# Summing squares over the partitions: a matmul with ones in place of GpSimd's all-partition sum

**Profiler page.** The page is one execution under the profiler, slowest core; times in us unless marked ns, Lnnn a source line. Parts: engine busy times, 40 slices in busy tenths (PEclk is TensorE's granted clock), DMA queues, the critical chain, the costliest instruction groups (busy, mean ns, idle before and its releaser), DMA issues.

```text
span 521.4 us, 8763 instructions
## 1 busy us (share of the span) xinstructions
PE 416.4 (80%) x2369; PEld 281.8 (54%) x2370; DVE 240.9 (46%) x486; ACT 190.1 (36%) x296; POOL 177.7 (34%) x325
## 2 busy tenths in 40 slices
PE   3689937937815511599999999999999999999991
PEld 3244623623512301267767776777777777777660
DVE  4567946946934649833323333333333332333330
ACT  2437648746735550042322232223322232223220
POOL 3231251051042003724433443434443443344321
PEclk9999978969965855599999999999999999999996
DMA  9990101101101228002112221121212211221200
GB/s 312 423 409 2 40 2 40 41 1 40 42 1 40 80 95 349 20 22 41 21 32 38 35 36 26 30 40 31 30 30 40 40 26 30 40 40 25 34 10 0
DMA packets 16223, 34.38 MB, mean 66 GB/s; under 512 B 2736, under 2 KB 13232, under 8 KB 14992
## 3 DMA queue, kind: packets, MB, share of 16 engines
q1 hardware_dynamic: 8288, 24.22, 12.1%
q0 software_dynamic: 7488, 9.32, 11.0%
q10 hardware_dynamic: 432, 0.66, 0.4%
HBM read 25.79 MB, written 9.31 MB: 67 GB/s over the span
## 4 chain that ended last, share of the span: by engine, by line
PE 66%; issue 11%; DVE 7%; ACT 7%; POOL 4%; DMA 2%; SPq 1%; POOLq 0%; ACTq 0%; DVEq 0%
PE psum L1215 27%; PE psum L1234 16%; PE psum L1226 6%; PE psum L1237 5%; PE psum L1068 3%; ACT gu L644 2%; DVE gu L811 2%; PE psum L1200 2%; DMA wo_s<-in_wo 2%; PE psum L1096 1%; PE psum L1053 1%; POOL newton L342 1%; ACT gu L653 1%; DVE mx L771 1%; DVE region_a L775 1%
## 5 line engine op out<-in xcount | busy, mean ns | idle before, releaser
L1215 PE MATMUL psum<-gu,region_b 128*128 x936 | 148.9, 317 | 1.3 <-DVE region_b L857 1.3
L1215 PEld LDWEIGHTS psum<-gu,region_b 128*128 128x128 f16 x936 | 92.6, 99 | 48.1 <-issue 1.9
L518 POOL DMA_INDIRECT out<-region_b,s_cur x39 | 62.4, 1600 | 143.1 <-DVE region_b L980 86.9
L971 DVE SCALAR_TENSOR_TENSOR region_b<-psum,inv_tile,region_b 128x352 f32<-128x352 f32 x78 | 45.4, 584 | 103.0 <-PE psum L1215 101.1
L1234 PE MATMUL psum<-region_a,region_b 128*128 x390 | 90.7, 380 | 0.8 <-ACT region_b L713 0.8
L1234 PEld LDWEIGHTS psum<-region_a,region_b 128*128 128x128 f32 x390 | 71.1, 190 | 9.1 <-issue 1.0
L713 ACT ACTIVATE region_b<-psum 128x512 f32<-128x512 f32 x39 | 23.3, 598 | 124.8 <-PE psum L1226 124.8
L980 DVE TENSOR_SCALAR region_b<-psum,w_slot 128x256 f32<-128x256 f32 x39 | 18.9, 484 | 81.9 <-PE psum L1237 81.9
L707 ACT ACTIVATE region_b<-psum,inv_tile 128x352 f32<-128x352 f32 x78 | 43.2, 555 | 28.9 <-PE psum L1215 28.9
L501 POOL DMA_INDIRECT region_b<-z_rows,g_cur x39 | 42.1, 1079 | 33.9 <-POOL g_cur L498 32.8
L1068 PE MATMUL psum<-region_a 128*128 128x512 f32 x64 | 36.9, 661 | 8.3 <-DVE region_a L775 6.8
(11 more groups left out here) (167 smaller groups left out, 468.0 us busy)
## 6 DMA issues: line engine op xcount, KB each, us to landing
gu<-in_w_gu SPq DMA_DIRECT2D x8, 1408.0 KB, 19.8
region_a<-in_w_dn SPq DMA_DIRECT2D x1, 5120.0 KB, 15.5
region_b<-in_x SPq DMA_DIRECT2D x4, 512.0 KB, 6.6
out<-region_b SPq DMA_DIRECT2D x4, 512.0 KB, 3.0
z_rows<-z_s SPq DMA_DIRECT2D x4, 512.0 KB, 2.9
region_b<-z_rows,g_cur POOLq DMA_INDIRECT x39, 2.9
out<-region_b,s_cur POOLq DMA_INDIRECT x39, 3.8
region_a<-in_w_dn_last SPq DMA_DIRECT2D x1, 512.0 KB, 17.1
```

Of the source, the lines that this page charges most:

```text
L518: pool.indirect_dma_start(out=out, out_offset=bass.IndirectOffsetOnAxis(ap=s_cur[:, s:s + 1], axis=0), in_=y_out[:, s], in_offset=None, bo ...
L971: dve.scalar_tensor_tensor(hid[:, c * CW:(c + 1) * CW], pg[:, 2 + c, 0:CW], inv_tile[:, bass.ds(t, 1)], gate[:, c * CW:(c + 1) * CW], ALU. ...
L1215: last = pe.matmul(pg[:, c, 0:CW], z[:, k], gu[:, bass.ds(e, 1), part, k, c * CW:(c + 1) * CW] .rearrange("p o n -> p (o n)"), start=(k == ...
```

**Timings so far.**

- time, median of 3 runs: 523.82 us (522.68 to 525.3)
- span of the profiled execution: 521.4 us
- attention and split of the weights: about 0 to 192 us
- routing: about 192 to 214 us
- experts: about 214 to 521 us
- busy: TensorE, VectorE, ScalarE, GpSimd: 80%, 46%, 36%, 34%

**Task.**

```python
x = x + xattn(layernorm(x), ctx, ctx, wq, wk, wv, wo, mask)   # 2 x 1024 tokens, D=256, 16 heads, 64 keys
x = x + ffn(layernorm(x), w_router, w_gate, w_up, w_down)

def ffn(x, w_router, w_gate, w_up, w_down):                   # 8 experts, I=704
    probs = softmax(einsum('th,eh->te', xf, w_router))
    topw, topi = top_k(probs, 2); topw = topw / sum(topw)
    combine = einsum('tk,tke->te', topw, one_hot(topi))
    gate = silu(einsum('th,eih->eti', xf, w_gate))
    up = einsum('th,eih->eti', xf, w_up)
    down = einsum('eti,ehi->eth', gate * up, w_down)
    return einsum('eth,te->th', down, combine)
```

**Modification.** The squares of each expert get a column of their own in `wsq`. TensorE multiplies a 128x128 matrix of ones with two columns, which leaves the sum over the partitions in every partition of a PSUM bank that the transposes also use; VectorE copies the two columns to `wsq_all`, and GpSimd goes on from there as before. The matmul stands behind the output projection of the group, the copy behind the residual add and its statistics; two later users of the PSUM bank wait for the copy.

```diff
+        ones = sb("ones", [P, P])
-        wsq = sb("wsq", [P, 2])
-        wsq_all = sb("wsq_all", [P, 2])
+        wsq = sb("wsq", [P, E])
+        wsq_all = sb("wsq_all", [P, E])
...
+            const(pool.memset(ones[:], 1.0))
...
             def scales(g):
-                pool.wait_ge(wsq_ready, 2 * g + 2)
-                pool.partition_all_reduce(wsq_all[:], wsq[:], P, bass.bass_isa.ReduceOp.add)\
-                    .then_inc(wsq_whole, 1)
                 pool.wait_ge(wsq_whole, g + 1)
                 base = g * 6
-                s2, we = wsq_all[:], wexp[:, 2 * g:2 * g + 2]
+                s2, we = wsq_all[:, 2 * g:2 * g + 2], wexp[:, 2 * g:2 * g + 2]
...
                 if g:
-                    act.wait_ge(wsq_whole, g)
                     act.wait_ge(lo_done, 2 * g)
                 act.activation(gu_part(2 * g, i).bitcast(BF16), gu_raw(e), ACT.Square,
-                               accum_out=wsq[:, i:i + 1]).then_inc(wsq_ready, 1)
+                               accum_out=wsq[:, e:e + 1]).then_inc(wsq_ready, 1)
...
+            def move_squares(g):
+                dve.wait_ge(wsq_summed, g + 1)
+                dve.tensor_copy(wsq_all[:, 2 * g:2 * g + 2], ps_n[:, 0:2]).then_inc(wsq_whole, 1)
...
                 add_x(g - 1)
+                move_squares(g - 1)
                 shift(g, 3)
...
             add_x(G - 1)
+            move_squares(G - 1)
             roots(dve, G - 1, 1)
...
                     if g:
                         pe.wait_ge(l_ready, min(g, G - 2))
+                        pe.wait_ge(wsq_whole, g)
...
+            def sum_squares(g):
+                pe.wait_ge(wsq_ready, 2 * g + 2)
+                pe.matmul(ps_n[:, 0:2], ones[:], wsq[:, 2 * g:2 * g + 2], start=True, stop=True)\
+                    .then_inc(wsq_summed, 1)
...
             def turn_z_rows(g):
                 pe.wait_ge(z_ready, (g + 1) * GT)
+                pe.wait_ge(wsq_whole, g + 1 if g < G - 2 else G)
...
                 project(g - 1)
+                sum_squares(g - 1)
                 turn_p(g, 1)
...
             project(G - 1)
+            sum_squares(G - 1)
             turn_z_rows(G - 2)
```

More of the change, by code:

```diff
@@ L64 @@
 FIRST = 1
-CONST_A, CONST_B = 7, 19
+CONST_A, CONST_B = 8, 20
 LO_UNIT = 4096.0
@@ L262, in block_kernel @@
         wsq_ready = sem("wsq_ready")
+        wsq_summed = sem("wsq_summed")
         wsq_whole = sem("wsq_whole")
@@ L818, in move_logits @@
                                 ps_n[:, 0:P].rearrange("p (j e) -> p j e", e=EP)[:, :, 0:E]).then_inc(l_ready, 1)
+            @of_group
+            def move_squares(g):
+                dve.wait_ge(wsq_summed, g + 1)
+                dve.tensor_copy(wsq_all[:, 2 * g:2 * g + 2], ps_n[:, 0:2]).then_inc(wsq_whole, 1)
             for g in range(-2, G):
```

**Effect.** The kernel now needs 4.1% less time.

The changed kernel took 502.62 us (502.33 to 503.28) against 524.31 us of the kernel before (522.68 to 525.3), medians of four runs each, a ratio of 0.9588 with a 95% interval of 0.9565 to 0.961. The span of the profiled execution fell from 521.4 to 500.7 us.

A forecast was written before the change was run, and what follows sets the result against it. The prediction took a chain crossing all engines in the attention stage as the bound. Three groups' 15.7 us and the last group's 2.8 us make 18.5 us; with 2 us from TensorE's clock it forecast 503.5 us, between 498 and 509 us.

The forecast's parts named there:

- The bound: Attention stage: a chain crossing all engines in order, not one engine's work; ScalarE's four waits for the scale total 33.3 us.
- The two gaps: GpSimd around the reduction: 5.75 us idle ahead of it and 7.53 us behind it; the change takes both away.
- Three groups at 5.2 us each: First three token groups: first scale step at 64.2 us in group 0, 5.2 us earlier; about 15.7 us for three.
- The last group, 2.8 us: Last token group: TensorE and VectorE stop in order for squares; high half starts near 183.1 us, not 185.92 us.
- TensorE's clock, 2 us: TensorE: shorter idle stretches keep its clock up more often, as in transposes after the wait; estimated 2 us in all.
- The way to a slower kernel: GpSimd's gaps stay before scale steps; TensorE and VectorE stops cost 0.6 us in three groups, 2.6 us last: 528 us; slower 0.03.

**Why the prediction was right.**

The kernel became faster because GpSimd's all-partition sum has idle time on both sides, a passage in and a passage out, and this stood between the squares of the expert weights and the scale that ScalarE was waiting for. The sum itself takes 0.41 us; in the first group GpSimd stood idle for 5.75 us ahead of it and for 7.53 us behind it. The passage out was the larger part: of the 37.79 us that the old kernel took from the squares to the first scale step, in four groups together, 29.16 us were the passage out and 7.01 us the time from the squares to the start of the sum. The new kernel took 13.63 us in all. When the sum was put back at its place, with a result that nobody read and the matmul still feeding the scales, the time rose from 502.62 us to 524.27 us, where the old kernel took 522.56 us beside it. When three such sums stood where GpSimd was idle anyway, the time was 503.11 us.

Point by point, against a forecast of 503.5 us and a measured 502.62 us:

- The bound. I had called the attention stage a chain across the engines, in which ScalarE's waits for the scale (33.3 us) are the weak point. Those waits fell to 9.9 us. The span fell by 20.7 us, and all of it had been gained by the start of routing (20.82 us); the stage of the experts did not move.
- The two gaps. I had set the gap ahead of the sum beside the one behind it, as if both stood in the chain. But the gap ahead of the sum began before the squares were done: in the first group only its last 1.74 us came behind them, in the last group only 0.13 us. The forecast did not suffer, as it was taken from the two ends, squares done and first scale step.
- Three groups at 5.2 us each. I had worked out from the first group how much earlier the scale comes, and there it measured 5.41 us; the next two brought 5.78 and 6.16 us, partly because in the old kernel the sum there started 1.99 and 3.15 us after the squares and not 1.74 us as in the first group. That makes 17.35 us in place of 15.7 us.
- The last group, 2.8 us. I had argued that it gains less, as TensorE and VectorE stop in order for the squares there. The scale came 6.81 us earlier, but from the first scale step to routing it took 3.65 us longer, all of it ahead of the high half (5.44 us in place of 1.78 us); 3.16 us were left. One reason is in the traces: the transposes of the normalized rows, which had run ahead of the squares, now stand behind them, and the router and the last normalization follow them. They also ran slower, after TensorE had stood idle for 4.61 us. The first line is from the old kernel, the second from the new one, and the third from the kernel with three sums where GpSimd was idle, where TensorE had stood idle for 2.53 us only:

```profile
171.86 1.04 PE L1123 MATMUL psum<-ident,z_s 128*128 128x128 f32 x8
...
159.73 1.91 PE L1137 MATMUL psum<-ident,z_s 128*128 128x128 f32 x8 [0.34 <-DVE wsq_all L822]
...
162.43 1.07 PE L1145 MATMUL psum<-ident,z_s 128*128 128x128 f32 x8 [0.34 <-DVE wsq_all L830]
```

  The mean granted clock was 0.63 from 159 to 162 us in the new kernel and 0.91 from 162 to 165 us in the third. No run separates the stops from the other work ahead of the high half on ScalarE.
- TensorE's clock, 2 us. I had expected shorter idle stretches to keep it up. This term was wrong. The transposes right after the first scale wait did go from 1.97 to 1.09 us, as argued, but the slow stretch moved into work that the chain waits for. The windows of both traces for corresponding stretches of groups 0, 1 and 2 (us, then busy time and instructions of the engines; then the granted clock, 1.00 being full speed, the share of the DMA engines and GB/s) show it, the kernel before first:

```profile
50.00:90.00 40.00, 29.04 (x141) 16.93 (x140) 26.29 (x38) 25.95 (x35) 12.56 (x43) 0.87 0.08 27
90.00:130.00 40.00, 29.10 (x148) 17.20 (x146) 26.32 (x35) 25.04 (x33) 9.33 (x27) 0.87 0.08 27
130.00:165.00 35.00, 17.45 (x84) 9.93 (x84) 20.42 (x30) 19.70 (x23) 9.28 (x27) 0.74 0.09 31
```

```profile
50.00:83.00 33.00, 26.32 (x146) 15.72 (x145) 24.71 (x34) 24.41 (x35) 11.78 (x41) 1.00 0.09 33
83.00:118.00 35.00, 27.73 (x133) 15.31 (x132) 26.16 (x35) 25.30 (x32) 8.89 (x26) 0.87 0.09 30
118.00:148.00 30.00, 19.59 (x95) 11.80 (x97) 20.97 (x32) 19.24 (x24) 8.80 (x26) 0.82 0.10 36
```

  The mean clock rose in the first and the third and was 0.87 both times in the second. But within the second the low clock now met work of the chain on TensorE, which the timeline and the granted clock around it show, the old kernel first and then the new one (L1123 and L1137 are the transposes of the normalized rows, L1096 and L1103 the matmuls of the probabilities with the values):

```profile
120.84 1.10 PE L1123 MATMUL psum<-ident,z_s 128*128 128x128 f32 x8 [0.15 <-ACT z_s L564]
...
124.86 1.06 PE L1096 MATMUL psum<-region_a,v_pad 128*32 128x512 f32 x8 [0.38 <-DVE logits L817]
...
120.80:127.00 6.20, 4.21 (x39) 2.35 (x40) 2.90 (x4) 5.21 (x7) 0.00 (x0) 1.00 0.24 85
```

```profile
108.22 1.67 PE L1137 MATMUL psum<-ident,z_s 128*128 128x128 f32 x8 [2.12 <-ACT z_s L564]
...
113.50 1.93 PE L1103 MATMUL psum<-region_a,v_pad 128*32 128x512 f32 x8 [0.49 <-DVE logits L816]
...
108.00:113.50 5.50, 3.22 (x25) 2.07 (x26) 1.24 (x2) 3.50 (x7) 0.00 (x0) 0.55 0.27 95
```

  Ahead of these transposes TensorE had now stood idle for 2.12 us, where it had 0.15 us before, and the matmuls behind them took 1.93 us, not 1.06 us. Between the first scale steps and the next squares the new kernel gained 0.31 us in the first group, lost 2.46 us in the second and gained 1.38 us in the third: 0.77 us lost in sum, where I had put 2 us gained. No run changes the clock alone, so these sums include whatever else moved there.
- The start. In the profiled execution the first squares came 1.08 us earlier, which I had not counted. It is not clearly the change's: in the kernel with three sums where GpSimd was idle, whose program is the same up to there, the squares were done at 60.08 us, in the new kernel at 58.68 us and in the old one at 59.76 us.
- The way to a slower kernel, that the gaps are not the sum's own and stay in front of the scale steps: they did not stay. Without the sum the first scale step follows VectorE's copy by 0.09 us in the first group.

So the mechanism and its main term were right. That the forecast came within 1 us is in part luck, as errors cancelled: about 2 us too little for the four groups and 1.08 us of start against some 2.8 us too much for the clock.

The Trainium skill, on its page "GPSIMD Engine Reference", section "2.1 Instruction dispatch", says that the first call of a freshly loaded GpSimd routine pays a load of approximately 6 us that no profile instruction shows. The traces fit this for the way in: GpSimd stood idle for 5.59 to 6.29 us ahead of the sums that did not have to wait for squares, at each of them and not only at the first; that a load fills this time, no run shows. The way back to ordinary instructions, 6.85 to 8.04 us in the runs, was the larger part of the wait here. Section "4.1 Engine selection" of the same page names GpSimd for a reduction along the partitions and section "4. When to use GPSIMD" calls it the only option for it. The measurement differs for these two columns: in the first group TensorE's matmul with ones took 0.28 us and VectorE's copy 0.12 us, with no such gap on either side.

**What to carry to other kernels.**

Look at the idle time on both sides of a special GpSimd instruction, not at its own record: here 0.41 us of work stood between 5.75 and 7.53 us of nothing. If such an instruction lies between a producer and a waiting consumer, take it off GpSimd, or place it where GpSimd is idle anyway: three sums there left the time at 503.11 us beside 502.62 us. Two sums in a row shared one passage: the second began 0.51 us after the first, and four such pairs cost some 2 us. When the sum moves to TensorE, mind that TensorE and the engine that copies the result now stop in order for its data: in the last group the scale came 6.81 us earlier, but the high half only 3.16 us.

**What the runs showed of the hardware.**

The passage in does not have to wait for the sum's data. In the old kernel's last group the request (a record MODIFY_POOL_CONFIG on GpSimd's queue) went out at 159.7 us, long before the squares were done at 176.61 us, and the sum started 0.13 us after them. Only the sum and the passage out were left on the chain, 7.53 us from squares to scale where the other groups had 9.67 to 10.80 us. In the kernel with the sum put back and in the one with the sum twice in a row, the sum of the last group also started 0.13 us after the squares. The view of the sum's line in the old kernel (durations in ns: min/median/max, first and last start in us), and then that of the first scale step's line, which carries the request to go back:

```profile
L437 POOLq MODIFY_POOL_CONFIG  x8: 5/11/11, 55.7 to 159.7; - x8
L437 POOL PARTITION_ALL_REDUCE wsq_all<-wsq x4: 407/408/410, 61.5 to 176.7; - x4
```

```profile
L450 POOLq MODIFY_POOL_CONFIG  x8: 82/83/83, 61.9 to 177.1; - x8
```

The records of the requests themselves last 5 to 83 ns; the time stands in the idle stretch behind them.

A second finding has no part in the change: in the first two groups of every run, the old kernel's too, one of GpSimd's 0.20 us steps of the square root took 3.01 to 3.05 us on the chain, while VectorE wrote the low half of the weights. In the new kernel's first group:

```profile
67.37 3.15 DVE L810 SCALAR_TENSOR_TENSOR gu<-gu,wscale 128x2816 f16<-128x2816 f32 x1 [2.13 <-ACT gu L652]
67.53 3.04 POOL L344 TENSOR_SCALAR newton<-newton 128x4 f32<-128x4 f32 x1
```

The step ended at 70.57 us, 0.05 us after VectorE's instruction. In the third group of every run it is a widening copy that took 3.17 or 3.18 us, where others take 0.40 us, beside the same instruction of VectorE. That the two get in each other's way is read from this coincidence; no run took them apart.
